# A graph network's edge sort: edges laid on 128 partitions with 157 places each, in place of 125 with 160

## The chip, the cores and the metric

The kernel runs on one core of a Trainium2 chip. The metric is the device time of one execution in microseconds. The kernel before takes 1892.39 us, the median of 3 runs (1889.78 to 1893.02).

## The reference

Four graph layers run one after the other on 625 nodes of 512 features, over the same 20000 edges (source, destination, one of 8 types, a weight, 64 attributes). After each layer the input is added and a layer norm taken. In short:

```python
# layer 0: one matrix per relation and direction, messages summed at the nodes
h_self = input @ W_self.T + b_self
H_all = jnp.einsum('rod,nd->rno', W_rel, input) + b_rel[:, None, :]
agg = segment_sum(H_all[rel, tails], heads) + segment_sum(H_all[rel + R, heads], tails)
# layer 1: low rank product, messages weighted by edge_weight and summed by edge
output = segment_sum(support[edge_col] * edge_val[:, None], edge_row) + bias
# layer 2: per edge
msg = relu(x[src] + edge_attr @ W_e + b_e);  aggr = segment_sum(msg, dst)
# layer 3: attention over the edges that come in at each node, twice, then an MLP
```

## The kernel before, in words

Everything that works on edges needs them grouped by destination tile and relation. The nodes form 5 tiles of 125 (`NT`, `T`), there are 8 relations, so 40 groups (`G`). A table in HBM, `sorted_rows`, has a row of 68 floats for each place: 64 attributes, source, local destination, weight, and the source as an integer. Each group owns 5 chunks of 128 places there (`CH` is 200 chunks), and 8 chunks more (`CHX` is 208) stay spare.

The sort stage builds that table and, beside it, computes the 17 products of x with a 512x512 matrix that layer 0 needs (`W_self`, then 16 relation matrices `W_rel`). Its parts are these.

- SyncE (`sync_sort`) issues all its loads and stores in one written order on one queue: the four edge lists (L386), x (L387), `W_self` and the first `W_rel` (L388, L389), the edge attributes into `rows` (L390), two more matrices (L392, L394), the store of product 0 (L397), 16 pieces that clear the table from a zeroed `pad` (L407), and then a loop that loads a matrix (L413) and stores a product. In the end it waits for all scatters (L423) and all product stores (L424) and loads the sorted table, tile by tile (L428).
- VectorE (`dve_sort`) turns the lists to floats, makes a key of tile and relation for every edge, a one-hot `hot` over the 40 groups (L788), a running count `rank` in each partition (L796), and after TensorE has summed the counts over the partitions (L515, L516) the place of each edge in the table (L821 to L831). Between them it makes the low part of x (L793).
- GpSimd (`pool_sort`) makes constants, the mask `keep` that restarts the running count at each group (L478), the low parts of the first 3 matrices (`split_rest`, L458), and then issues one indirect DMA for each column of edges (L489): 160 of them, each of which writes 125 rows, one of each partition, to their places. It waits for the places, the attributes (`attr_in`), and the cleared table first (L483 to L486).
- ScalarE rounds the high parts of the matrices (L671, L677) and of x (L652), and copies products out of PSUM (L659), which has to wait until the product before has been stored, as `product` is one buffer. TensorE turns x (L504) and multiplies (L540).

Edge e lies on partition e // 160, at column e % 160 (`EC`). The stages behind (the count of edges from L561, and layers 0 to 3) see only the sorted table. Nothing reorders the instructions: each engine takes them as written.

Of the kernel before, what the change touches and what calls it, by code (L numbers as in the profile page):

```python
# [6 lines left out]
F16 = mybir.dt.float16  # L7
# [13 lines left out]
D = 512  # L21
KD = D // P
E = 20000
EC = E // T
R = 8
G = NT * R
GC = 5
# [14 lines left out]
HALVES = ((0, H0), (H0, N - H0))  # L42
HALVES_P = ((0, 512), (512, NP - 512))
HALVES_B = ((0, 512), (512, N - 512))
TURNS = (4, 4, 4, 4, 3, 3, 3)
T2 = T + 1
PRODUCTS = 1 + 2 * R
# [12 lines left out]
def program(nc, x, src, dst, edge_attr, edge_type, edge_weight, p0, p1, p2, p3, out):  # L60

    with ExitStack() as ctx:
# [18 lines left out]
        def place(name, shape, dt=F32, at=None):  # L81

            size = 1
            for n in shape[1:]:
                size *= n
            if at is None:
                at = last[0]
                last[0] += up(size)
            return nc.alloc_sbuf_tensor_at(name, shape, dt, offset=base_bytes + 4 * at)
# [31 lines left out]
        def view(tensor, at, shape, parts=P):  # L121

            size = 1
            for n in shape:
                size *= n
            v = tensor[0:parts, at:at + size]
            if len(shape) == 2:
                v = v.rearrange("p (a b) -> p a b", b=shape[1])
            return v

        def two_banks(b, parts, n=N):
# [1 line left out]
            return PS[0:parts, b:b + 2, :].rearrange("p b n -> p (b n)")[:, 0:n]  # L133


        rows = view(annex, 0, [EC, ROW], T)
        hot = place("hot", [T, G, EC], F16, arena_at)
        keep = place("keep", [T, G, EC], F16, arena_at + G * EC // 2)
        rank = view(arena, G * EC, [G, EC], T)
        past = view(arena, 0, [CH, G], 1)  # L140
        (src_f, dst_f, typ_f, wgt, tile, key, dst_l, slot_f, lo_f, hi_f) = [
            view(pairs, n * EC, [EC], T) for n in range(10)]
        (src_i, dst_i, typ_i, slot_i, lo_i, hi_i, pos_i) = [
            view(pairs, n * EC, [EC], T).bitcast(I32) for n in range(10, 17)]
        (cnt, chunks_f, upto, start, base, ones_g) = [view(pairs, 17 * EC + n * G, [G]) for n in range(6)]
        chunks_i = view(pairs, 17 * EC + 6 * G, [G]).bitcast(I32)
        group_no = xT[:, 0:G]
        chunk_no = xT[0:1, G:G + CH]
        group_f = xT[0:1, G + CH:G + 2 * CH]
        before = xT[0:T, 600:600 + T]  # L150
        ones_m = xT[0:T, 800:800 + P]
        pad = view(wadj, 0, [CHX // PIECES, ROW])
        crowded = xT[:, 950:951]
        slots_f = xT[:, 960:960 + G]
# [6 lines left out]
        hot_lo = place("hot_lo", [P, 4, P], FR, pairs_at + 64 + 8 * P)  # L161


        x_hi = place("x_hi", [P, KD * N], FR, arena_at + 2 * G * EC)
        x_lo = place("x_lo", [P, KD * N], FR, arena_at + 2 * G * EC + up(KD * N))
        mat_at = arena_at + 2 * G * EC + 2 * up(KD * N)
        mat_hi = place("mat_hi", [P, KD, D], FR, mat_at)
        mat_lo = place("mat_lo", [P, KD, D], FR, mat_at + KD * D)
        mat = (view(arena, mat_at - arena_at + 2 * KD * D, [KD, D]), view(wadj, CHX // PIECES * ROW, [KD, D]))
        product = view(annex, EC * ROW, [NT, D], T)  # L170


        here = place("here", [P, NT, N], FR, annex_at)
# [80 lines left out]

        edges_in = sem("edges_in")
        attr_in = sem("attr_in")
        pad_ready = sem("pad_ready")
        cleared = sem("cleared")
        x_in = sem("x_in")
# [122 lines left out]


        def sync_sort(sp):
            for tile_to, row in ((src_i, src), (dst_i, dst), (typ_i, edge_type), (wgt, edge_weight)):
                sp.dma_start(tile_to, row.rearrange("(p c) -> p c", p=T)).then_inc(edges_in, 16)  # L386
            sp.dma_start(xN[0:T, :, :], x.rearrange("(t p) d -> p t d", p=T)).then_inc(x_in, 16)  # L387
            sp.dma_start(mat[0], p0["W_self"]).then_inc(mat_in[0], 16)  # L388
            sp.dma_start(mat[1], p0["W_rel"][0]).then_inc(mat_in[1], 16)  # L389
            sp.dma_start(rows[:, :, 0:EA], edge_attr.rearrange("(p c) e -> p c e", p=T)).then_inc(attr_in, 16)  # L390
            sp.wait_ge(mat_lo_ready, KD)
            sp.dma_start(mat[0], p0["W_rel"][1]).then_inc(mat_in[0], 16)  # L392
            sp.wait_ge(mat_lo_ready, 2 * KD)
            sp.dma_start(mat[1], p0["W_rel"][2]).then_inc(mat_in[1], 16)  # L394
            def store(i):
                sp.wait_ge(product_out, emptied(i, NT - 1))
                sp.dma_start(products[ds(i, 1)].rearrange("a (t p) d -> p (a t) d", p=T), product  # L397
                             ).then_inc(product_stored, 16)

            store(0)  # L400

            sp.wait_ge(pad_ready, 1)
            piece = CHX // PIECES * ROW
            for n in range(PIECES):
                if n == PIECES // 4:
                    store(1)
                sp.dma_start(table_p[:, n * piece:(n + 1) * piece],  # L407
                             pad.rearrange("p c e -> p (c e)")).then_inc(cleared, 16)

            def load_matrix(i, j):  # L410

                sp.wait_ge(mat_lo_ready, (i - 1) * KD)
                sp.dma_start(mat[j], p0["W_rel"][ds(i - 1, 1)].rearrange("a p k o -> p (a k) o")).then_inc(mat_in[j], 16)  # L413


            with sp.Fori(0, R - 2) as pair:
                for j in range(2):
                    load_matrix(pair * 2 + 4 + j, j)
                    store(pair * 2 + 2 + j)
            load_matrix(PRODUCTS - 1, 0)  # L420
            for i in range(PRODUCTS - 3, PRODUCTS):
                store(i)
            sp.wait_ge(scattered, 16 * EC)  # L423
            sp.wait_ge(product_stored, 16 * (PRODUCTS + 1))  # L424

            with sp.Fori(0, NT) as t:
                sp.wait_ge(sorted_in, t * 16 + 16)
                sp.dma_start(annex[:, ds(t * TC * ROW, TC * ROW)],  # L428
                             table_p[:, ds(t * TC * ROW, TC * ROW)]).then_inc(sorted_in, 16)
# [31 lines left out]
        def pool_sort(pool):  # L461
# [12 lines left out]
                            pattern=[[-1, P]], channel_multiplier=1).then_inc(consts, 1)  # L474

            g.affine_select(out=before, in_=before, compare_op=ALU.is_gt, fill=0.0, base=0,
                            pattern=[[1, T]], channel_multiplier=-1).then_inc(consts, 1)
            g.memset(keep[:, :, :], 1.0).then_inc(g_step, 1)  # L478
            pool.wait_ge(g_step, 3)
            g.memset(keep[:, :, 0:1], 0.0).then_inc(keep_ready, 1)  # L480
            for i in range(BY_POOL):
                split_rest(pool, g, i, i % 2)
            pool.wait_ge(slots_ready, 1)  # L483
            pool.wait_ge(rows_ready, 1)
            pool.wait_ge(attr_in, 16)
            pool.wait_ge(cleared, 16 * PIECES)  # L486

            for c in range(EC):
# [19 lines left out]
        def pe_sort(pe):  # L508
            pe.wait_ge(consts, 6)
            pe.wait_ge(x_in, 16)  # L510
            transposes(xN)
            pe.wait_ge(x_split, 1)
            multiply(pe, 0, 0, first=True)
            pe.wait_ge(ranked, 1)
            nc.tensor.matmul(PS[0:T, 7, 0:G], before, cnt[0:T, :], start=True, stop=True)  # L515
            nc.tensor.matmul(PS[:, 7, G:2 * G], ones_m, cnt[0:T, :], start=True, stop=True).then_inc(prefixed, 1)  # L516
            with pe.Fori(0, R) as pair:
                for j in range(2):
                    multiply(pe, pair * 2 + 1 + j, 1 - j)
            pe.wait_ge(product_out, emptied(PRODUCTS - 1, NT - 1))  # L520
# [246 lines left out]
        def dve_sort(dve):  # L767
            v = nc.vector

            def step(ins):  # L770
                link(dve, ins)

            v.memset(pad, 0.0).then_inc(v_step, 1)
            v_steps[0] += 1
            dve.wait_ge(v_step, v_steps[0])
            v.memset(pad[:, :, DSTL:DSTL + 1], -1.0).then_inc(pad_ready, 1)
            step(v.memset(ones_g, 1.0))
            dve.wait_ge(edges_in, 64)
            v.tensor_copy(src_f, src_i)
            v.tensor_copy(dst_f, dst_i)  # L780
            step(v.tensor_copy(typ_f, typ_i))
# [1 line left out]
            for t in range(2, NT):  # L783
# [1 line left out]
            step(v.scalar_tensor_tensor(out=key, in0=tile, scalar=float(R), in1=typ_f, op0=ALU.mult, op1=ALU.add))  # L785
            step(v.scalar_tensor_tensor(out=dst_l, in0=tile, scalar=-float(T), in1=dst_f, op0=ALU.mult, op1=ALU.add))
            dve.wait_ge(consts, 6)
            step(v.tensor_tensor(hot[:, :, :], key.unsqueeze(1).broadcast_to([T, G, EC]),  # L788
                                 group_no[0:T, :].unsqueeze(2).broadcast_to([T, G, EC]), ALU.is_equal))
            dve.wait_ge(xt_ready, NT)  # L790
            for b in range(NT):
                at = slice(b * 4 * T, (b + 1) * 4 * T)
# [2 lines left out]
            dve.wait_ge(keep_ready, 1)  # L795
            step(v.tensor_tensor_scan(rank.rearrange("p g c -> p (g c)"), keep[:, :, :].rearrange("p g c -> p (g c)"),  # L796
                                      hot[:, :, :].rearrange("p g c -> p (g c)"), 0.0, ALU.mult, ALU.add))
            v.tensor_copy(cnt[0:T, :], rank[:, :, EC - 1:EC].rearrange("p g a -> p (g a)")).then_inc(ranked, 1)
            for col, what in ((SRC, src_f), (DSTL, dst_l), (WGT, wgt)):
                v.tensor_copy(rows[:, :, col:col + 1], what.unsqueeze(2))  # L800
            v.tensor_copy(rows[:, :, SRCI:SRCI + 1].bitcast(I32), src_i.unsqueeze(2)).then_inc(rows_ready, 1)
# [13 lines left out]
            step(v.tensor_scalar(start, start, float(P), None, ALU.mult))  # L815
            step(v.tensor_tensor(start, start, slots_f, ALU.subtract))
            step(v.scalar_tensor_tensor(out=start, in0=start, scalar=crowded, in1=slots_f, op0=ALU.mult, op1=ALU.add))
            step(v.tensor_tensor(base[0:T, :], start[0:T, :], PS[0:T, 7, 0:G], ALU.add))
            step(v.tensor_scalar(base[0:T, :], base[0:T, :], -1.0, None, ALU.add))

            step(v.tensor_tensor(rank, rank, base[0:T, :].unsqueeze(2).broadcast_to([T, G, EC]), ALU.add))  # L821
            step(v.tensor_tensor(rank, rank, hot[:, :, :], ALU.mult))
            step(v.tensor_reduce(slot_f, rank.rearrange("p g c -> p c g"), X, ALU.add))

            step(v.tensor_copy(slot_i, slot_f))
            v.tensor_scalar(lo_i, slot_i, P - 1, None, ALU.bitwise_and)
# [999 lines left out]
```

## Time and profile before

| | |
|---|---|
| median of 3 runs | 1892.39 us |
| span of the profiled execution | 1876.7 us, 24233 instructions |
| PE, PEld, DVE, ACT, POOL busy | 82%, 57%, 48%, 39%, 24% |
| chain that ended last, by engine | PE 59%, POOL 12%, DMA 8%, DVE 8%, issue 7%, SPq 3%, ACT 2% |
| largest line of that chain | POOL sorted_rows L489, 11% |
| software_dynamic DMA queue (issued by GpSimd) | 23920 packets, 58.85 MB, 11.7% of 16 engines |
| hardware_dynamic DMA queue (issued by SyncE) | 52765 packets, 116.04 MB, 18.1% |

The profile is of one execution; its own time is shown as its span, from the first to the last instruction. The median of the timed runs is 15.7 us longer than that span. "Busy" shares are averages over stages with different limits; the sort stage is roughly the first 403 us of the span. In the chain, "issue" is time in which the engine waited for nothing that the profile shows, and an engine's name with a q is its queue of instructions. The DMA share is the mean busy share of the core's 16 DMA engines: 0.31 is 5 engines of 16 kept busy.

### The profile page before, as it was taken

Reading aid. Unit: us, or ns where it says so; the run is one execution under the profiler, and the core shown is the slowest. Engines: PE = TensorE matmul, PEld = TensorE weight load, DVE = VectorE, ACT = ScalarE, POOL = GpSimd, SP = SyncE. Lnnn points to the kernel's source line nnn. Section 1 sums busy time; section 2 is a strip of 40 time slices with the busy share of each in tenths; the row PEclk is TensorE's granted clock in tenths of the full one; section 3 lists DMA queues with packets and bytes.
Section 4 is the critical chain, followed back from the end, with each engine's and each line's share of the span. In section 5 each row is a group of like instructions: output and inputs, shape, how many; then the busy total and the mean of one; then the engine's idle time right before and its main releaser. Section 6 shows DMA issues by size and latency. Waiting matters only on the chain.

```text
span 1876.7 us, 24233 instructions
## 1 busy us (share of the span) xinstructions
PE 1538.4 (82%) x6434; PEld 1076.6 (57%) x6434; DVE 897.1 (48%) x1881; ACT 730.0 (39%) x1619; POOL 451.5 (24%) x394
## 2 busy tenths in 40 slices
PE   3468888729999799997399999988498988999594
PEld 3356666518888688885255555565355656466361
DVE  7601111116666766674598888821213331333604
ACT  1123223217777543441266666623213542155210
POOL 6127667730000100000266666610000000000000
PEclk9778999859999899998699999999699998999797
DMA  4465455333000133323376666700302000200000
GB/s 124 157 231 153 145 160 160 108 115 126 0 0 0 43 122 118 115 95 113 108 206 198 199 194 202 198 10 0 117 0 101 1 0 0 89 0 0 1 1 27
DMA packets 76723, 175.35 MB, mean 93 GB/s; under 512 B 14064, under 2 KB 27876, under 8 KB 72333
## 3 DMA queue, kind: packets, MB, share of 16 engines
q1 hardware_dynamic: 52765, 116.04, 18.1%
q0 software_dynamic: 23920, 58.85, 11.7%
q8 instruction: 18, 0.29, 0.1%
q14 instruction: 20, 0.16, 0.0%
HBM read 137.68 MB, written 37.00 MB: 93 GB/s over the span
## 4 chain that ended last, share of the span: by engine, by line
PE 59%; POOL 12%; DMA 8%; DVE 8%; issue 7%; SPq 3%; ACT 2%; DVEq 0%; ACTq 0%; POOLq 0%; PEldq 0%
POOL sorted_rows L489 11%; PE PS L627 10%; PE PS L568 7%; PE PS L1524 4%; PE PS L1503 4%; PE PS L1478 4%; PE PS L1489 4%; PE PS L561 4%; DMA arena<-x_plus_b_e,xT 3%; PE PS L1512 3%; PE PS L1185 3%; PE PS L1190 2%; PE PS L1252 2%; PE PS L1562 2%; PE PS L1555 2%
## 5 line engine op out<-in xcount | busy, mean ns | idle before, releaser
L1134 POOL DMA_INDIRECT arena<-x_plus_b_e,xT x203 | 201.4, 992 | 379.1 <-DMA xT<-sorted_rows 290.3
L489 POOL DMA_INDIRECT sorted_rows<-annex,pairs x160 | 199.8, 1249 | 99.7 <-issue 99.7
L540 PE MATMUL PS<-mat_hi,x_hi 128*125 128x512 f32 x340 | 145.3, 427 | 76.9 <-ACT annex L659 44.4
L1338 DVE TENSOR_TENSOR arena<-PS,arena 128x512 f32<-128x512 f32 x203 | 140.1, 690 | 35.4 <-PE PS L1177 13.2
L561 PE MATMUL PS<-hot_src,hot_dst 128*125 128x512 f32 (+1 forms) x400 | 101.7, 335 | 56.7 <-DVE hot_src L869 56.7
L540 PE MATMUL PS<-mat_lo,x_hi 128*125 128x512 f32 x340 | 142.6, 419 | 0.0
L540 PE MATMUL PS<-mat_hi,x_lo 128*125 128x512 f32 x340 | 141.6, 416 | 0.0
L1588 ACT ACTIVATE arena<-arena 125x625 f32<-125x625 f32 x80 | 65.4, 817 | 178.9 <-DVE arena L1676 178.9
L1672 DVE CUSTOM_DVE_ANT_0 arena<-PS,pairs 125x625 f32<-125x625 f32 x80 | 64.6, 808 | 142.3 <-PE PS L1503 141.9
L540 PEld LDWEIGHTS PS<-mat_hi,x_hi 128*125 128x125 f32 x340 | 68.0, 200 | 102.0 <-ACT annex L659 51.1
L1176 PE MATMUL PS<-w_e_hi,attr_t 128*128 128x512 f32 x203 | 123.4, 608 | 0.0
L700 ACT ACTIVATE hot_hi<-hot_dst,w_hi 128x125 fp32r<-128x125 f32 x200 | 80.3, 402 | 94.9 <-DVE hot_src L869 51.6
L1185 PE MATMUL PS<-arena,hot_dst 128*125 128x512 f32 x200 | 108.9, 626 | 0.0
L869 DVE TENSOR_SCALAR hot_src<-node_f,annex 128x626 fp32r<-128x626 f32 x200 | 107.8, 539 | 0.2 <-issue 0.2
L568 PE MATMUL PS<-hot_src,hot_hi 128*125 128x512 f32 (+1 forms) x400 | 102.1, 336 | 1.8 <-ACT hot_lo L700 1.7
L1503 PE MATMUL PS<-arena 128*125 128x512 f32 (+1 forms) x320 | 100.2, 436 | 2.0 <-DVE annex L1661 2.0
L568 PE MATMUL PS<-hot_src,hot_lo 128*125 128x512 f32 (+1 forms) x400 | 101.2, 334 | 0.0
L561 PEld LDWEIGHTS PS<-hot_src,hot_dst 128*125 128x125 f32 x400 | 59.4, 188 | 67.3 <-DVE hot_src L869 58.2
L1524 PE MATMUL PS<-arena 125*128 125x512 f32 (+1 forms) x320 | 97.6, 432 | 0.0
L1478 PE MATMUL PS<-xT,annex 128*128 128x313 f32 (+1 forms) x256 | 71.6, 443 | 14.1 <-DMA annex<-in_L_bs 13.4
L1281 ACT ACTIVATE msg_hi<-arena 128x512 fp32r<-128x512 f32 x101 | 63.9, 633 | 48.4 <-DVE arena L1338 48.2
L868 DVE TENSOR_SCALAR hot_dst<-node_f,annex 128x125 fp32r<-128x125 f32 x200 | 57.2, 286 | 52.8 <-PE PS L568 51.1
(225 smaller groups left out, 3105.3 us busy)
## 6 DMA issues: line engine op xcount, KB each, us to landing
x_times_w<-annex SPq DMA_DIRECT2D x17, 1250.0 KB
arena<-x_times_w SPq DMA_DIRECT2D x17, 1250.0 KB
wadj<-in_L_W_rel SPq DMA_DIRECT2D x8, 1024.0 KB, 16.5
arena<-in_L_W_rel SPq DMA_DIRECT2D x8, 1024.0 KB, 16.5
annex<-in_L_W SPq DMA_DIRECT2D x4, 2048.0 KB, 9.9
sorted_rows<-wadj SPq DMA_DIRECT2D x16, 442.0 KB, 6.6
xT<-sorted_rows SPq DMA_DIRECT2D x103, 68.0 KB
annex<-sorted_rows SPq DMA_DIRECT2D x5, 1360.0 KB, 5.9
```

Source lines behind the costliest of these rows:

```text
L489: g.indirect_dma_start(out=table, out_offset=bass.IndirectOffsetOnAxis(ap=pos_i[:, c:c + 1], axis=0), in_=rows[:, c, :], in_offset=None).t ...
L540: mm = nc.tensor.matmul(PS[0:T, bank_of(j, t), :], a[:, at:at + T], b[:, k, :], start=(k == 0 and n == 0), stop=(k == KD - 1 and n == 2))
L561: mm(PS[0:T, bank + at // 512, 0:n], hot_dst[:, c % 4, 0:T], hot_src[:, c % 4, at:at + n], start=(i == 0), stop=(i == GC - 1))
L568: ins = mm(PS[0:T, 4 + at // 512, 0:n], part[:, c % 4, 0:T], hot_src[:, c % 4, at:at + n], start=(c == 0 and part is hot_hi), stop=(c == T ...
L627: mm = t_.matmul(PS[0:T, t, :], edges, part[:, k, :], start=False, stop=(k == NT - 1 and part is h_lo[side]), skip_group_check=True)
L1134: g.indirect_dma_start(out=x_src[:, j, :], out_offset=None, in_=xb_rows, in_offset=bass.IndirectOffsetOnAxis(ap=row_buf[:, j, SRCI:SRCI + ...
L1176: t_.matmul(PS[:, edge_bank(j), :], attr_t[:, j % 4, :], w_e_hi[:, :], start=True, stop=False)
L1185: ins = t_.matmul(PS[0:T, bank, :], hot_dst2[:, j % 4, 0:T].bitcast(F32), msg[:, j // 2 % 2, :], start=alone, stop=alone, skip_group_check ...
L1338: v.tensor_tensor(msg_in[:, j % 4, :], PS[:, edge_bank(j), :], x_src[:, j, :], ALU.add).then_inc(msg_sum, 1)
L1478: mm = t_.matmul(PS[:, use % 8, 0:n], w_qkvs[w][:, k, m * P:(m + 1) * P], xTk[:, k, at:at + n], start=(k == 0), stop=(k == KD - 1))
L1503: mm = t_.matmul(PS[0:T, n % 2 * 2 + at // 512, 0:m], q_t[h % 2][:, h // 2, t * T:(t + 1) * T], k_t[:, h // 2, at:at + m], start=True, sto ...
L1524: mm = t_.matmul(PS[:, 6 + at // 512, 0:m], val[:, st, h * P:(h + 1) * P], probs_t[:, h % 2, st * N + at:st * N + at + m], start=(h % 2 == ...
```

## The change

`EC` becomes 157 and the edges lie on all 128 partitions: 127 full ones with 157 edges, and the last with `LAST`, 61. The 96 places left on the last partition get a relation number of 320 (`NO_TYPE`), which no group has, and their place in the table is computed as 25600 plus the column, in the spare chunks. Each load of edges becomes two, of 127 partitions and of the last one. VectorE presets the lists, and GpSimd zeroes the attributes of the last 32 partitions from column 61 on; SyncE waits for both ahead of the loads that overwrite them.

```diff
-EC = E // T
+EC = -(-E // P)
+LAST = E - (P - 1) * EC
...
+NO_TYPE = G * R
...
         def sync_sort(sp):
+            sp.wait_ge(tail_set, 2)
+            whole = (P - 1) * EC
             for tile_to, row in ((src_i, src), (dst_i, dst), (typ_i, edge_type), (wgt, edge_weight)):
-                sp.dma_start(tile_to, row.rearrange("(p c) -> p c", p=T)).then_inc(edges_in, 16)
+                sp.dma_start(tile_to[0:P - 1, :], row[0:whole].rearrange("(p c) -> p c", c=EC)).then_inc(edges_in, 16)
+                sp.dma_start(tile_to[P - 1:P, 0:LAST], row[whole:E].rearrange("(p c) -> p c", c=LAST)).then_inc(edges_in, 16)
...
-            sp.dma_start(rows[:, :, 0:EA], edge_attr.rearrange("(p c) e -> p c e", p=T)).then_inc(attr_in, 16)
+            sp.wait_ge(tail_cleared, 1)
+            sp.dma_start(rows[0:P - 1, :, 0:EA], edge_attr[0:whole, :].rearrange("(p c) e -> p c e", c=EC)).then_inc(attr_in, 16)
+            sp.dma_start(rows[P - 1:P, 0:LAST, 0:EA], edge_attr[whole:E, :].rearrange("(p c) e -> p c e", c=LAST)
+                         ).then_inc(attr_in, 16)
...
             g.memset(keep[:, :, 0:1], 0.0).then_inc(keep_ready, 1)
+            pool.wait_ge(keep_ready, 1)
+            g.memset(rows[P - 32:P, LAST:EC, 0:EA], 0.0).then_inc(tail_cleared, 1)
+            pool.wait_ge(tail_cleared, 1)
             for i in range(BY_POOL):
                 split_rest(pool, g, i, i % 2)
             pool.wait_ge(slots_ready, 1)
             pool.wait_ge(rows_ready, 1)
-            pool.wait_ge(attr_in, 16)
+            pool.wait_ge(attr_in, 32)
...
         def dve_sort(dve):
+            for whole, value in ((src_i, 0), (dst_i, 0), (typ_i, NO_TYPE)):
+                ins = v.memset(whole, value)
+            ins.then_inc(tail_set, 1)
+            v.memset(wgt, 0.0).then_inc(tail_set, 1)
...
-            dve.wait_ge(edges_in, 64)
+            dve.wait_ge(edges_in, 128)
...
             step(v.tensor_reduce(slot_f, rank.rearrange("p g c -> p c g"), X, ALU.add))
+
+            step(v.tensor_scalar(src_f, node_f[:, 0:EC], float(CH * P), None, ALU.add))
+            step(v.scalar_tensor_tensor(out=typ_f, in0=typ_f, scalar=float(NO_TYPE), in1=src_f, op0=ALU.is_equal, op1=ALU.mult))
+            step(v.tensor_tensor(slot_f, slot_f, typ_f, ALU.add))
```

The rest of the diff gives the sort's operands 128 partitions and 157 columns, and moves the buffers behind them.

On SyncE, at the start of the program, the queue of transfers is this before (`pairs` holds the edge lists, `xN` x, `arena` and `wadj` the matrices, `annex` the rows with the attributes; the last numbers are partitions and what lies on each):

```order
L386 DMA pairs_51<-in_src 125x160
L386 DMA pairs_51<-in_dst 125x160
L386 DMA pairs_51<-in_edge_type_8 125x160
L386 DMA pairs_51<-in_edge_weight 125x160
L387 DMA xN_49<-in_x 125x5x512
L388 DMA arena_55<-in_L0_W_self 128x2048
L389 DMA wadj_52<-in_L0_W_rel 128x2048
L390 DMA annex_57<-in_edge_attr_64 125x160x64
L392 DMA arena_55<-in_L0_W_rel 128x2048 [waits mat_lo_ready]
```

and this after the change, from the second edge list on:

```order
L394 DMA pairs_51<-in_dst 127x157
L395 DMA pairs_51<-in_dst 1x61
L394 DMA pairs_51<-in_edge_type_8 127x157
L395 DMA pairs_51<-in_edge_type_8 1x61
L394 DMA pairs_51<-in_edge_weight 127x157
L395 DMA pairs_51<-in_edge_weight 1x61
L396 DMA xN_49<-in_x 125x5x512
L397 DMA arena_55<-in_L0_W_self 128x2048
L398 DMA wadj_52<-in_L0_W_rel 128x2048
L400 DMA annex_57<-in_edge_attr_64 127x157x64 [waits tail_cleared]
L401 DMA annex_57<-in_edge_attr_64 1x61x64
L404 DMA arena_55<-in_L0_W_rel 128x2048 [waits mat_lo_ready]
```

The order of the transfers stays. The five that carried 125 partitions of edges are now ten, of 127 partitions and of 1, and x and the matrices are cut as before.

On GpSimd, from the mask `keep` to the end of the scatters, before:

```order
L478 MEMSET keep 125x6400
L480 MEMSET keep 125x40
L458 TENSOR_TENSOR mat_lo<-arena,mat_hi 128x512 x4
L458 TENSOR_TENSOR mat_lo<-wadj,mat_hi 128x512 x4
L458 TENSOR_TENSOR mat_lo<-arena,mat_hi 128x512 x4
L489 DMA sorted_rows<-annex,pairs 26624x68 x160
```

and after:

```order
L490 MEMSET keep 128x6280
L492 MEMSET keep 128x40
L494 MEMSET annex 32x96x64
L470 TENSOR_TENSOR mat_lo<-arena,mat_hi 128x512 x4
L470 TENSOR_TENSOR mat_lo<-wadj,mat_hi 128x512 x4
L470 TENSOR_TENSOR mat_lo<-arena,mat_hi 128x512 x4
L504 DMA sorted_rows<-annex,pairs 26624x68 x157
```

One memset of 32 partitions comes in ahead of the low parts, and there are 157 scatters (of 128 rows) for 160 (of 125).

## Rows read from the trace of the kernel before

**Rows 1.** Chain of waits, 0 to 620 us: start, duration, what.

```profile
7.01 17.79 DMA wadj<-in_L_W_rel
...
54.01 24.09 SPq L392
...
78.62 18.51 DMA x_times_w<-annex
...
128.53 1.36 POOL sorted_rows L489
...
399.83 2.98 DMA sorted_rows<-annex,pairs
```

**Rows 2.** SyncE's queue in order of time: start, duration, line, transfer.

```profile
7.63 1.01 SPq L390 DMA_DIRECT2D annex<-in_edge_attr  x1
43.90 34.21 SPq L392 DMA_DIRECT2D arena<-in_L_W_rel  x1
```

**Rows 3.** Busy time by stretch, then granted TensorE clock, DMA share and GB/s.

```profile
25.00:76.00 51.00, 32.50 (x124) 25.25 (x124) 45.00 (x29) 7.35 (x13) 23.38 (x8) 0.88 0.32 93
80.00:84.00 4.00, 0.00 (x0) 0.00 (x0) 2.27 (x8) 1.23 (x3) 0.53 (x1) 0.50 1.04 424
```

**Rows 4.** DMA queues, 25 to 76 us: packets, MB, share of 16 engines.

```profile
q1 hardware_dynamic: 1152, 4.72, 32.0%
```

**Rows 5.** DMA queues, 2.5 to 5 us.

```profile
q1 hardware_dynamic: 435, 0.27, 35.1%
```

**Rows 6.** DMA queues, 355 to 358 us.

```profile
q1 hardware_dynamic: 166, 0.34, 31.3%
```

**Rows 7.** DVE, PE and ACT in order of time, sort stage.

```profile
1.08 0.80 DVE L773 MEMSET wadj<- 128x884 f32 x1 [0.94 <-PEq L1814]
...
5.75 2.65 DVE L779 CAST pairs<-pairs 125x160 f32<-125x160 int32 x1 [3.69 <-DMA pairs<-in_edge_weight]
...
25.07 3.02 DVE L793 TENSOR_TENSOR x_lo<-PS,x_hi 128x500 fp32r<-128x500 f32 x5 [7.25 <-ACT x_hi L652]
...
82.20 0.24 DVE L831 CAST pairs<-pairs 125x160 int32<-125x160 f32 x1
...
19.95 4.40 PE L504 MATMUL PS<-ident,xN 125*128 125x125 f32 x20 [19.95 <-DMA xN<-in_x]
```

**Rows 8.** POOL in order of time.

```profile
2.88 5.43 POOL L478 MEMSET keep<- 125x6400 f16 x1
...
25.57 18.30 POOL L458 TENSOR_TENSOR mat_lo<-arena,mat_hi 128x512 fp32r<-128x512 f32 x4 [16.92 <-ACT mat_hi L677]
...
197.61 1.20 POOL L489 DMA_INDIRECT sorted_rows<-annex,pairs  x1 [8.64 <-issue]
199.11 1.18 POOL L489 DMA_INDIRECT sorted_rows<-annex,pairs  x1 [0.30 <-issue]
...
265.15 1.19 POOL L489 DMA_INDIRECT sorted_rows<-annex,pairs  x1 [7.84 <-issue]
...
331.53 1.19 POOL L489 DMA_INDIRECT sorted_rows<-annex,pairs  x1 [6.25 <-issue]
...
395.35 1.19 POOL L489 DMA_INDIRECT sorted_rows<-annex,pairs  x1 [2.71 <-issue]
```

**Rows 9.** GpSimd's gathers of layer 2, line L1134: durations in ns, and one pause.

```profile
L1134 POOL DMA_INDIRECT arena<-x_plus_b_e,xT x203: 940/947/1392, 917.7 to 1217.8; - x102
...
1086.36 0.94 POOL L1134 DMA_INDIRECT arena<-x_plus_b_e,xT  x1 [2.01 <-issue]
```

**Rows 10.** What SyncE's queue waited for, 0 to 420 us: total, times, longest.

```profile
SPq L426 <- DMA sorted_rows<-annex,pairs: 20.3, 1, 20.3
SPq L424 <- DMA x_times_w<-annex: 14.2, 1, 14.2
```

**Rows 11.** ACT and SyncE's queue around one product.

```profile
162.89 0.30 SPq L397 DMA_DIRECT2D x_times_w<-annex  x1
...
177.51 2.54 ACT L659 COPY annex<-PS 125x512 f32<-125x512 f32 x5 [5.75 <-DMA x_times_w<-annex]
```

More of the change, by code:

```diff
@@ L133, in two_banks @@
             return PS[0:parts, b:b + 2, :].rearrange("p b n -> p (b n)")[:, 0:n]
[L136 to L139, printed above, removed]
+        rows = view(annex, 0, [EC, ROW])
+        hot = place("hot", [P, G, EC], F16, arena_at)
+        keep = place("keep", [P, G, EC], F16, arena_at + up(G * EC // 2))
+        rank_at = 2 * up(G * EC // 2)
+        rank = view(arena, rank_at, [G, EC])
         past = view(arena, 0, [CH, G], 1)
         (src_f, dst_f, typ_f, wgt, tile, key, dst_l, slot_f, lo_f, hi_f) = [
-            view(pairs, n * EC, [EC], T) for n in range(10)]
+            view(pairs, n * EC, [EC]) for n in range(10)]
         (src_i, dst_i, typ_i, slot_i, lo_i, hi_i, pos_i) = [
-            view(pairs, n * EC, [EC], T).bitcast(I32) for n in range(10, 17)]
+            view(pairs, n * EC, [EC]).bitcast(I32) for n in range(10, 17)]
         (cnt, chunks_f, upto, start, base, ones_g) = [view(pairs, 17 * EC + n * G, [G]) for n in range(6)]
@@ L149, in program @@
         group_f = xT[0:1, G + CH:G + 2 * CH]
-        before = xT[0:T, 600:600 + T]
-        ones_m = xT[0:T, 800:800 + P]
+        before = xT[:, 600:600 + P]
+        ones_m = xT[:, 800:800 + P]
         pad = view(wadj, 0, [CHX // PIECES, ROW])
@@ L161, in program @@
         hot_lo = place("hot_lo", [P, 4, P], FR, pairs_at + 64 + 8 * P)
-        x_hi = place("x_hi", [P, KD * N], FR, arena_at + 2 * G * EC)
-        x_lo = place("x_lo", [P, KD * N], FR, arena_at + 2 * G * EC + up(KD * N))
-        mat_at = arena_at + 2 * G * EC + 2 * up(KD * N)
+        sort_end = up(rank_at + G * EC)
+        x_hi = place("x_hi", [P, KD * N], FR, arena_at + sort_end)
+        x_lo = place("x_lo", [P, KD * N], FR, arena_at + sort_end + up(KD * N))
+        mat_at = arena_at + sort_end + 2 * up(KD * N)
         mat_hi = place("mat_hi", [P, KD, D], FR, mat_at)
@@ L169, in program @@
         mat = (view(arena, mat_at - arena_at + 2 * KD * D, [KD, D]), view(wadj, CHX // PIECES * ROW, [KD, D]))
-        product = view(annex, EC * ROW, [NT, D], T)
+        product = view(annex, up(EC * ROW), [NT, D], T)
         here = place("here", [P, NT, N], FR, annex_at)
@@ L256, in program @@
         attr_in = sem("attr_in")
+        tail_set = sem("tail_set")
+        tail_cleared = sem("tail_cleared")
         pad_ready = sem("pad_ready")
@@ L476, in pool_sort @@
             g.affine_select(out=before, in_=before, compare_op=ALU.is_gt, fill=0.0, base=0,
-                            pattern=[[1, T]], channel_multiplier=-1).then_inc(consts, 1)
+                            pattern=[[1, P]], channel_multiplier=-1).then_inc(consts, 1)
             g.memset(keep[:, :, :], 1.0).then_inc(g_step, 1)
@@ L514, in pe_sort @@
             pe.wait_ge(ranked, 1)
-            nc.tensor.matmul(PS[0:T, 7, 0:G], before, cnt[0:T, :], start=True, stop=True)
-            nc.tensor.matmul(PS[:, 7, G:2 * G], ones_m, cnt[0:T, :], start=True, stop=True).then_inc(prefixed, 1)
+            nc.tensor.matmul(PS[:, 7, 0:G], before, cnt, start=True, stop=True)
+            nc.tensor.matmul(PS[:, 7, G:2 * G], ones_m, cnt, start=True, stop=True).then_inc(prefixed, 1)
             with pe.Fori(0, R) as pair:
@@ L787, in dve_sort @@
             dve.wait_ge(consts, 6)
-            step(v.tensor_tensor(hot[:, :, :], key.unsqueeze(1).broadcast_to([T, G, EC]),
-                                 group_no[0:T, :].unsqueeze(2).broadcast_to([T, G, EC]), ALU.is_equal))
+            step(v.tensor_tensor(hot[:, :, :], key.unsqueeze(1).broadcast_to([P, G, EC]),
+                                 group_no.unsqueeze(2).broadcast_to([P, G, EC]), ALU.is_equal))
             dve.wait_ge(xt_ready, NT)
@@ L797, in dve_sort @@
                                       hot[:, :, :].rearrange("p g c -> p (g c)"), 0.0, ALU.mult, ALU.add))
-            v.tensor_copy(cnt[0:T, :], rank[:, :, EC - 1:EC].rearrange("p g a -> p (g a)")).then_inc(ranked, 1)
+            v.tensor_copy(cnt, rank[:, :, EC - 1:EC].rearrange("p g a -> p (g a)")).then_inc(ranked, 1)
             for col, what in ((SRC, src_f), (DSTL, dst_l), (WGT, wgt)):
@@ L817, in dve_sort @@
             step(v.scalar_tensor_tensor(out=start, in0=start, scalar=crowded, in1=slots_f, op0=ALU.mult, op1=ALU.add))
-            step(v.tensor_tensor(base[0:T, :], start[0:T, :], PS[0:T, 7, 0:G], ALU.add))
-            step(v.tensor_scalar(base[0:T, :], base[0:T, :], -1.0, None, ALU.add))
-            step(v.tensor_tensor(rank, rank, base[0:T, :].unsqueeze(2).broadcast_to([T, G, EC]), ALU.add))
+            step(v.tensor_tensor(base, start, PS[:, 7, 0:G], ALU.add))
+            step(v.tensor_scalar(base, base, -1.0, None, ALU.add))
+            step(v.tensor_tensor(rank, rank, base.unsqueeze(2).broadcast_to([P, G, EC]), ALU.add))
             step(v.tensor_tensor(rank, rank, hot[:, :, :], ALU.mult))
             step(v.tensor_reduce(slot_f, rank.rearrange("p g c -> p c g"), X, ALU.add))
+            step(v.tensor_scalar(src_f, node_f[:, 0:EC], float(CH * P), None, ALU.add))
+            step(v.scalar_tensor_tensor(out=typ_f, in0=typ_f, scalar=float(NO_TYPE), in1=src_f, op0=ALU.is_equal, op1=ALU.mult))
+            step(v.tensor_tensor(slot_f, slot_f, typ_f, ALU.add))
             step(v.tensor_copy(slot_i, slot_f))
```

## The prediction

> **What bounds the kernel now.** I read the chain of waits first. In the sort stage it runs from the first matrix loads through SyncE's queue into GpSimd's scatters at 128.53 us and leaves them at 399.83, 2.98 us before the last one lands [rows 1]. So the whole stage is bound by what comes ahead of the first scatter, and then by 160 scatters.
>
> What comes ahead is a load. SyncE's queue in order of time shows the attribute load issued at 7.63 us, and behind it the load of the second relation matrix, whose issue alone takes 34.21 us, to 78.11 [rows 2]. The chain has 24.09 us of that [rows 1]. The windows say why: from 25 to 76 us the DMA share is 0.32 at 93 GB/s, and in the stretch behind, with matrices of 128 partitions in flight, 1.04 at 424 GB/s [rows 3]. 0.32 of 16 engines is 5. The 125-partition attribute load keeps 5 engines busy, the matrix behind it has to wait for it, and at the first column it fills about 56 us. So I ask of each transfer in the diff how many engines carry it.
>
> The rows give a pattern for that: 125 partitions, 5 engines [rows 3, 4]; stores of products, again 125 partitions, 31.3%, 5 engines [rows 6]; the edge lists, 125 partitions, 35.1%, 5 to 6 engines [rows 5]; 128 partitions, all 16 [rows 3]. 5 is the largest number up to 16 that divides 125, and 16 divides 128. The change cuts the loads into 127 partitions and 1. 127 is prime. By this pattern it goes on one engine.
>
> No row here shows a transfer of 127 partitions. The Trainium skill, DMA: Bandwidth & Descriptors, section on why a DMA increments its semaphore by 16, says the number of engines is the largest one up to 16 that divides the slowest dimension of both sides, and names 127 partitions as a case of one engine; by it the sum below stands, and without it I would give the pattern above the same place at a somewhat lower chance.
>
> **The change part by part.**
>
> The attribute load. In rows 4, 32.0% of 16 engines over 51 us is 261.1 us of engine time for 4.72 MB: 18.08 GB/s an engine, 227 ns for each of 1152 packets of 4 KB. The whole load, 5.12 MB on 5 engines, is 56.6 us, and as the next matrix is issued to its end at 78.11, it lies at about 23 to 80 us. Now 127x157 rows of 256 B, 5.104 MB, at 18.08 GB/s on one engine: 282.3 us. The 61 rows behind them, 0.016 MB, 0.9 us. Difference: 283.2 - 56.6 = +226.6 us. From both sides: one engine alone has less competition, so at best the rate of the product stores, 0.34 MB in 15.0 us of engine time, 22.7 GB/s [rows 6], 225 us (+169); at worst packets that stop at a partition's end, 10 of them for 157 rows as for 160, 1270 packets of 227 ns, 288 us (+232). I take +226.6, the row of the same rows of 256 B.
>
> The edge lists. In rows 5, 0.351 x 16 x 2.5 us is 14.0 us for 435 packets, 32.3 ns each. Four lists of 125 packets on 5 engines are 3.2 us; 4 x 128 packets on one are 16.5 us: +13.3 us on the engine that x's first share, the matrices' first shares and the attributes queue on. x behind them is a fifth of 625 packets, 125 of 90 ns [rows 6], 11.3 us, where before it shared with the matrices from about 5.9 us until it released TensorE at 19.95 [rows 7], 14.1 us. So between +10.5 and +13.3 us; I take +12. Four presets on VectorE ahead of the first issue, 157 columns each where 884 took 0.80 us [rows 7], are 0.6 us; with the later start, +1 us. The attributes then start at 23 + 13 = 36 us.
>
> Work covered by this load. GpSimd's memset of 96 x 64 floats is near the 5.43 us of the mask's 6400 [rows 8], so SyncE may issue the attributes at about 15 us, when that one engine is still busy with the lists: nothing. If that cover were gone it would be 6 us. x arrives some 11 us later, and with it the transposes, the low part of x, the running count and products 0 and 1. VectorE's lists come at about 19 in place of 5.75 us [rows 7]; it had 7.25 us idle ahead of the low part of x, which moves too. The places were ready at 82.4 us [rows 7] and would be at some 95 us, with three more small operations; they are needed after 320. All of that, and the 2% saved on the wide operations, lies under the attribute load. It costs nothing and gains nothing.
>
> What the attributes hold up. SyncE's next matrix cannot be issued before they drain, as now [rows 2], so products 2 to 16, the clearing and the scatters all move. From the end of the attributes at about 80 us to the first scatter there are 48.7 us (matrices, store of product 0 at 78.62 with its 18.51 us, clearing [rows 1]), and none of it changes. First scatter: 128.5 + 1 + 12 + 226.6 = 368 us, +240.
>
> The scatters. One with 125 rows takes 1.18 to 1.20 us and 0.30 to the next [rows 8]. Four times there is a pause, 8.64, 7.84, 6.25 and 2.71 us, 25.4 in all, each after 39 scatters (counted between these rows). The gathers, the only GpSimd transfers here with 128 rows, take 0.94 to 0.95 us and show one pause like this, 2.01 us ahead of the 114th [rows 9]. If 125 rows go 25 to an engine and 128 rows 8, and each transfer takes one place more, then 39 x 26 = 1014 and 113 x 9 = 1017: the same space filled. So with 128 rows I expect one or two pauses and 157 x 1.25 = 196 us, plus 5: about 201 in place of 271. At worst the pace and the pauses stay: 157 x 1.49 + 24 = 258. But the stage's other half then decides. The last product store landed 20.3 us before SyncE's wait for the scatters ended [rows 10], so no more than 20.3 us comes out of faster scatters. Even at 1.49 us a scatter with one pause of 5 us, 239 us against 254 to the last store, it is that. I take -20.3. With pace and pauses as now, it is 3 x 1.49 and one pause, some -10; at the very least -4.5.
>
> The products. A cycle is a store that lands 14.6 us after its issue and then 2.5 us of copies [rows 11]; scatters spread over 16 engines may make it shorter, down to the 11.3 us of its own packets. I leave it at 0, with -28 at the low end (14 products by 2 us) as ScalarE waits for the store in each.
>
> The Trainium skill, Trainium Kernel Development and Optimization, Best Practices, asks to tile always to 128 partitions. On GpSimd, the rows of the gathers agree (0.95 us for 128 rows against 1.19 for 125 [rows 8, 9]); for the loads, the sum would hold only if they were cut to 128.
>
> **The sum.** +1 + 12 + 226.6 - 20.3 = +219.3 us. On the profiled span, 1876.7 + 219.3 = 2096 us; the timed median is 15.7 us above the span now, and I carry that: 1892.4 + 219.3 = 2111.7 us, rounded 2112.
>
> **The rivals.**
>
> A. The 127 partitions are spread over all 16 engines, 8 to each. Then the attributes take 56.6 x 5/16 = 17.7 us, 39 less; lists and x are no slower; the scatters give up to 20.3. Result 1892 - 39 - 20 = 1833 us, faster. For it: the cut of 128 partitions does use 16. Against it: 125 partitions would spread as well that way and keep to 5. It decides as soon as a 127-row transfer gets 3 engines or more: 3 engines need 94 us, +38, less the 20 and some of the products' gain. 6%.
>
> B. One engine, but the others' transfers pass it. Matrices and products go on during the load, and only the scatters wait: from 320 us on, 201 us, to 524, in place of 403: +121, 2013 us. For it: the scatters' attributes are all that is needed late, and 15 engines are idle. Against: a matrix of 128 partitions has a share on the busy engine, and now its issue does not end before the attributes do [rows 2]. 6%.
>
> C. One engine, and the scatters gain no more than their count, -4.5: 2128 us. For it: the gathers differ in direction and size, so their pace may not carry over. Against: the pauses' count fits rows on an engine. 12%; within the range.
>
> **How the numbers follow.** The forecast holds 70%, with a spread of its own from 2084 (products quicker by 28) to 2117 (packets that stop at partition ends). C holds 12% and with such packets reaches 2133. An engine that alone runs at the stores' rate, 57 us less, would give 2055; 5%. B and A hold 6% each, no change 1%. The range takes in the forecast and C with some us on both sides for the start, and of the quicker engine a part. Range 2070 to 2138. A measurement here tells some 0.2%, 4 us, from no change. Faster 6% (A), same 1%, slower 93%.
>
> **What would show it.** The DMA share of the profile should stand at 0.06 for over 280 us, at 18 GB/s, from about 36 to 320 us. SyncE's issue of the second relation matrix should take until about 318. The first scatter starts near 368, takes 0.95 to 1.2 us, with one pause of some us near the 114th, and the wait that ends last before the sorted rows are loaded is one for a product store. TensorE stands still from some 90 to 325 us. The stages behind should be as long as now. I am wrong if the share stands at 0.3 or above during the attributes (A), or if products are made during them (B).

## The result: 2095.86 us, 1.108 times the kernel before

| | before | changed |
|---|---|---|
| timed median | 1892.7 us (1889.78 to 1896.69, 4 runs) | 2095.86 us (2093.94 to 2098.62, 4 runs) |
| ratio | | 1.1083, 95% interval 1.1057 to 1.1108 |
| span of the profiled execution | 1876.7 us | 2093.7 us |
| sorted table ready to load | 403.18 us | 607.84 us |

The changed kernel is 203 us slower, and the sort stage is 204.7 us longer. Its page, in 40 slices of 52 us, shows where:

```profile
PE   2400005789959999799974999998949897989694
...
DMA  2000006545532000233332766663030200020000
GB/s 75 19 18 18 18 18 236 172 164 167 167 140 109 0 0 0 80 119 116 116 109 90 203 200 199 203 200 87 0 105 0 90 1 1 0 80 0 0 0 24
```

From the second slice to the sixth only 18 or 19 GB/s move, and from the third to the sixth TensorE stands still. SyncE's queue (start, duration, line, transfer) names what they are:

```profile
21.64 0.89 SPq L400 DMA_DIRECT2D annex<-in_edge_attr  x1
22.57 297.03 SPq L401 DMA_DIRECT2D annex<-in_edge_attr  x1
319.65 0.81 SPq L404 DMA_DIRECT2D arena<-in_L_W_rel  x1
```

Compare this with [rows 2]. The small transfer of the last partition is issued behind the one of 127 partitions, and its issue takes 297.03 us, until the large one has drained. The relation matrix that was issued at 43.90 before now goes at 319.65. A window of that stretch (busy time of PE, PEld, DVE, ACT, POOL; granted clock; DMA share; GB/s) and its packets, to compare with [rows 3, 4]:

```profile
60.00:300.00 240.00, 21.02 (x90) 16.54 (x88) 32.50 (x30) 4.08 (x7) 4.00 (x4) 0.55 0.08 18
...
q1 hardware_dynamic: 17000, 4.35, 8.0%
```

17000 rows of 256 B in 240 us are one each 14.1 ns. Before, a packet was 16 rows and took 227 ns, 14.2 ns a row, on each of 5 engines. The pace of an engine is the same; there is one of them for five. (The share is 0.08 where one engine in 16 is 0.0625, as packets of 18 ns start every 14.1 and overlap.)

The scatters, on GpSimd, and the waits of SyncE's queue in the sort stage (total, times, longest):

```profile
L504 POOL DMA_INDIRECT sorted_rows<-annex,pairs x157: 954/958/1356, 370.2 to 575.3; - x157
...
520.29 1.03 POOL L504 DMA_INDIRECT sorted_rows<-annex,pairs  x1 [5.21 <-issue]
...
SPq L409 <- ACT annex L674: 175.2, 15, 14.9
...
SPq L436 <- DMA x_times_w<-annex: 11.3, 1, 11.3
```

Compared with [rows 8, 10], a scatter takes 0.958 us in place of 1.19, with one pause in place of four, and the wait that ends last is for a product store, no longer for the scatters.

### The profile page after: what moved, and what is told of

The parts are those of the page before. It is cut to its first block, busy times and chain, and to the rows that moved or that the text cites. A ratio compares the mean times of both kernels' runs of the same rounds, so it can differ in the third digit from the quotient of the medians.

```text
span 2093.7 us, 24244 instructions
## 1 busy us (share of the span) xinstructions
PE 1543.1 (74%) x6434; PEld 1081.4 (52%) x6434; DVE 897.4 (43%) x1888; ACT 729.5 (35%) x1619; POOL 408.0 (19%) x392
## 4 chain that ended last, share of the span: by engine, by line
PE 50%; DMA 17%; SPq 16%; DVE 8%; issue 4%; ACT 3%; POOL 1%; DVEq 0%; ACTq 0%; POOLq 0%; PEldq 0%
SPq L401 14%; DMA x_times_w<-annex 11%; PE PS L642 9%; PE PS L583 7%; PE PS L1501 3%; PE PS L576 3%; DMA arena<-x_plus_b_e,xT 3%; PE PS L1512 3%; PE PS L1547 3%; PE PS L1526 3%; PE PS L1535 2%; PE PS L1208 2%; PE PS L1275 2%; PE PS L1585 2%; PE PS L1578 2%
## 5 line engine op out<-in xcount | busy, mean ns | idle before, releaser
L504 POOL DMA_INDIRECT sorted_rows<-annex,pairs x157 | 153.6, 978 | 78.8 <-issue 52.5
L470 DVE TENSOR_TENSOR mat_lo<-wadj,mat_hi 128x512 fp32r<-128x512 f32 x28 | 19.3, 693 | 338.7 <-PE PS L555 254.3
L576 PE MATMUL PS<-hot_src,hot_dst 128*125 128x512 f32 (+1 forms) x400 | 105.9, 347 | 32.8 <-DVE hot_src L892 32.8
L686 ACT CAST mat_hi<-arena 128x512 fp32r<-128x512 f32 x32 | 19.8, 630 | 315.0 <-DMA arena<-in_L_W_rel 271.9
L583 PE MATMUL PS<-hot_src,hot_hi 128*125 128x512 f32 (+1 forms) x400 | 106.4, 348 | 1.1 <-ACT hot_lo L715 0.8
```

The source lines that it names most:

```text
L504: g.indirect_dma_start(out=table, out_offset=bass.IndirectOffsetOnAxis(ap=pos_i[:, c:c + 1], axis=0), in_=rows[:, c, :], in_offset=None).t ...
L576: mm(PS[0:T, bank + at // 512, 0:n], hot_dst[:, c % 4, 0:T], hot_src[:, c % 4, at:at + n], start=(i == 0), stop=(i == GC - 1))
L583: ins = mm(PS[0:T, 4 + at // 512, 0:n], part[:, c % 4, 0:T], hot_src[:, c % 4, at:at + n], start=(c == 0 and part is hot_hi), stop=(c == T ...
```

## The experiments

All kernels below are timed against the kernel before, with 4 to 10 executions each, but for the one on 127 rows, which is a single execution. A cut changes only into which transfers the same bytes go; the waits on the semaphores are raised to match.

**The attributes alone cut otherwise.** The changed kernel, with one edit:

```diff
-            sp.dma_start(rows[0:P - 1, :, 0:EA], edge_attr[0:whole, :]...)
+            for a, b in ((0, 112), (112, 127)):
+                sp.dma_start(rows[a:b, :, 0:EA], edge_attr[a * EC:b * EC, :]...)
```

> The changed kernel with only the attribute load cut otherwise: 112 partitions, 15 and 1, in place of 127 and 1. Theory (a transfer is carried by as many engines as the largest number up to 16 that divides its partitions, each at 18.1 GB/s): the load takes 7 x 157 rows at 14.1 ns = 15.5 us on 16 engines and 2.2 us on 15, 18 in place of 280 us. SyncE's store of product 0 then no longer waits for the attributes but for the low parts of the second matrix, at 69 us, so that about 248 us of the 280 come back: 1848 us. Rival (the time comes from the extra transfer for the last partition, whose issue took 297 us): 2096 us, as this transfer stays.

Measured: 1848.67 us, 0.9753 of the kernel before (0.971 to 0.9796), 247 us less than the changed kernel. So the whole loss, and more, is in how one transfer is cut. The rival falls: the transfer of the last partition is still there, and its issue takes 4.54 us. But one part of the theory missed. SyncE's queue, the DMA row from 45 to 60 us, and two windows behind it:

```profile
21.64 43.30 SPq L401 DMA_DIRECT2D annex<-in_edge_attr  x2
65.00 4.54 SPq L402 DMA_DIRECT2D annex<-in_edge_attr  x1
...
q1 hardware_dynamic: 1387, 2.47, 107.2%
...
60.00:65.50 5.50, 5.50 (x18) 4.26 (x18) 3.70 (x3) 0.38 (x1) 3.53 (x3) 0.69 0.29 76
67.00:71.00 4.00, 4.00 (x21) 3.29 (x20) 1.88 (x5) 2.39 (x5) 1.32 (x2) 1.00 1.40 76
```

16 engines move 165 GB/s together, 10.3 each, not 18.1 each. Their packets hold 7 rows (2.47 MB in 1387). From 60 us on a share of 0.29, about 5 engines, is left with the 112 partitions; that these are the five that x with its 125 partitions had kept busy is my reading, not shown. The 15 partitions come behind them in packets of one row, and with a share of 1.40 they too move only 76 GB/s. So the load goes from about 30 to about 73 us, some 43 us where I expected 18. The time came out as forecast because the load was not what the chain waited for: the low parts of the second matrix, which I had taken as the bound, were ready at 71.11 us and let the store of product 0 go at 73.18, and the scatters need the attributes only at 122.66.

**Two engines.** The attributes cut into 122, 5 and 1 partitions.

> The changed kernel with the attribute load cut into 122, 5 and 1 partitions; 122 is 2 times a prime. Theory: 2 engines, share 0.16 (as the packets show), 61 x 157 x 14.1 ns = 135 us, and 2 us for 5 partitions: 145 us less than the changed kernel, 1951 us. Rival (anything but 127 spreads well): about 1848 us.

Measured: 1956.95 us, 1.0323 (1.0279 to 1.0367). From 60 to 150 us:

```profile
60.00:150.00 90.00, 22.24 (x91) 17.40 (x89) 32.77 (x30) 4.08 (x7) 4.29 (x4) 0.61 0.16 37
...
q1 hardware_dynamic: 12750, 3.26, 15.9%
```

Share and bandwidth are twice those of 127 partitions. 122 is neither small nor much unlike 127; its largest divisor up to 16 is 2. With 1 engine at 18 GB/s, 2 at 37 and 5 at 93 [rows 3], the engine's pace is constant and the divisor sets their number. The sorted table is ready at 468.58 us, 139.3 earlier than in the changed kernel (forecast 145).

**Lists alone.** The changed kernel with each edge list cut into 112, 15 and 1, the attributes left on 127.

> The changed kernel with only the four edge lists cut into 112, 15 and 1 partitions; the attributes stay on 127. Theory: the lists take 4 in place of 16.5 us of the first engine, x releases TensorE some 11 us earlier than 35.3, the attributes start and end 12 us earlier, all moves with them: 2095.9 - 12 = 2084 us. Rival (the later start is covered by the attribute load): 2096.

Measured: 2089.62 us, 6.2 less. TensorE gets x at 22.91 us in place of 35.27 and the first scatter starts at 357.95 in place of 370.19, both 12 us earlier as expected; the sorted table is ready 11.1 us earlier, at 596.79. The stages behind, which no edit touches, took 5 us more in this profile (1491.1 against 1485.9 us). With the other cuts of the changed kernel they took 1484.5 to 1490.9 us, so 5 us is within what they vary by, and its cause is open. The rival falls: almost nothing of the later start is covered.

**Both cut.**

```diff
-                sp.dma_start(tile_to[0:P - 1, :], row[0:whole]...)
+                for a, b in ((0, 112), (112, 127)):
+                    sp.dma_start(tile_to[a:b, :], row[a * EC:b * EC]...)
```

> The changed kernel with the attribute load and the four lists cut into 112, 15 and 1 partitions. Theory: as attr16, and the lists take some 4 us in place of 16.5, x releases TensorE at about 21 in place of 35.3 us: 1848 - 13 = 1835 us, faster than the kernel before (1892.7). The scatters keep about 0.96 us each with one pause. Rival (the wait for the presets or the memset of the last rows costs the start): x still at over 30 us, 1848.

Measured: 1840.01 us, 0.9712 (0.9671 to 0.9754). x reaches TensorE at 24.56 us, the first scatter starts at 110.73, and the sorted table is ready at 349.18, 258.7 us earlier than in the changed kernel. SyncE's last wait is again 11.3 us for a product store.

**The old layout with the attributes cut.** The kernel before, 125 partitions of 160, cut into 112 and 13.

> The kernel before (125 partitions of 160) with the attribute load cut into 112 and 13 partitions. Theory: 56.6 us of load become 18, the DMA share is 1.0 in it, but of the 38 us only about 21 come back, as product 1 then bounds the store behind it (TensorE ends it at 76 us): 1872 us. The scatters still take 1.19 us with a pause after each 39. Rival (all of the load is on the path): 1854 us. Rival (the engine count isn't set by the cut): 1893 us.

Measured: 1870.24 us, 0.9871 (0.9826 to 0.9916). Scatters took 1.19 us and paused four times, each after 39, as before, and SyncE's last wait was for them. The new layout with the attributes alone cut takes 1848.67 us, 22 us less. That is not yet the scatters' part of the change, as the lists on one engine cost the new layout its start: its first scatter is at 122.66 us, here at 109.86. From the first scatter to the sorted table it is 239.2 us there and 274.4 here, so the scatters' part is 35 us, held down by the product stores.

**The product stores.** The kernel with both cut, and:

```diff
-                sp.dma_start(products[ds(i, 1)].rearrange("a (t p) d -> p (a t) d", p=T), product
-                             ).then_inc(product_stored, 16)
+                to = products[ds(i, 1)].rearrange("a (t p) d -> p (a t) d", p=T)
+                for a, b in ((0, 112), (112, 125)):
+                    sp.dma_start(to[a:b], product[a:b]).then_inc(product_stored, 16)
```

(with the waits on that semaphore doubled).

> both16 with the product stores, too, cut into 112 and 13 partitions. The wait that ends last before the sorted rows are loaded is now for a product store (11.3 us), and a cycle is 16.4 us: 13.8 to the store's landing and 2.5 of copies. Theory: the store lands in some 6 us, a cycle is TensorE's 14.3 us and a little, 15 cycles give back 27 us, until the scatters bind again at about 11 + 17 us: 1840 - 27 = 1813 us. Rival (the store's landing is bound by the queue or by HBM, not by its 5 engines): 1840.

Measured: 1796.08 us, 0.9501 (0.9465 to 0.9537): faster than both kernels, by 96.6 and 299.8 us. Two copies of a product in a row, on ACT, and the queue's waits up to 306 us:

```profile
200.18 3.29 ACT L677 COPY annex<-PS 125x512 f32<-125x512 f32 x5
...
214.06 3.29 ACT L677 COPY annex<-PS 125x512 f32<-125x512 f32 x5
...
SPq L441 <- DMA sorted_rows<-annex,pairs: 11.3, 1, 11.3
SPq L439 <- DMA x_times_w<-annex: 5.8, 1, 5.8
```

A cycle is 13.9 us, the copy no longer waits for the store before, and the scatters bind again. I missed by 17 us. 13 of them are the start, which I had left where it was: the first two stores land sooner too, and the first scatter starts at 97.94 in place of 110.73.

**The layout by itself.** The same cuts of lists, attributes and stores, in the layout of before.

> The kernel before (125 partitions of 160 places) with lists, attributes and product stores all cut into 112 and 13 partitions: stores16 without the change under study. Theory: the first scatter starts near 98 us as there, but a scatter of 125 rows goes on 5 engines and takes 1.49 us a step with four pauses, 160 of them 271 us in place of 204.7 for the 157 of stores16: 1796 + 66 = 1862 us. Rival (the stores were the bound, and the layout gives little): about 1800 us.

Measured: 1852.1 us, 0.9795 (0.9765 to 0.9826). The first scatter starts at 96.90 us and SyncE waits 69.8 us for the scatters after the products are stored. So with lists, attributes and stores cut alike, 128 partitions in place of 125 save 56 us. The idea of the change holds; its transfers undid it.

**Scatters of 127 rows.** The kernel with both cut, and `pos_i[0:127, ...]` and `rows[0:127, ...]` in the scatter; the last partition's 61 edges are left out.

> both16 with each scatter writing 127 rows in place of 128; the last partition's 61 edges are left out of the table. Theory (the space that a pause marks holds some 1017 entries, a scatter takes its rows on one engine and one more, and 127 rows go on one engine): 128 entries a scatter, a pause after each 7, some 22 pauses. Rows on one engine: 127 x 272 B at the store's rate of 22.7 GB/s are 1.5 us, so the pace itself holds. Rival (GpSimd's transfers spread over all 16 engines whatever the rows): one pause, 0.96 us each, as with 128.

Measured: 2189.74 us in one execution. GpSimd in order of time, and all scatters:

```profile
109.87 2.72 POOL L506 DMA_INDIRECT sorted_rows<-annex,pairs  x1 [27.05 <-issue]
...
127.56 2.55 POOL L506 DMA_INDIRECT sorted_rows<-annex,pairs  x1 [0.30 <-issue]
137.65 2.54 POOL L506 DMA_INDIRECT sorted_rows<-annex,pairs  x1 [7.54 <-issue]
...
L506 POOL DMA_INDIRECT sorted_rows<-annex,pairs x157: 2543/2547/5522, 109.9 to 696.9; - x157
```

Seven scatters, a pause, seven more: 22 pauses in all, as expected. That the pace holds was wrong: 2.547 us each. A scatter also lands later, a median of 7.2 us after its issue in place of 4.4. The three times lie on a line. If rows on the busiest engine are 8, 25 and 127 (for 128, 125 and 127 rows), GpSimd takes 0.958, 1.187 and 2.547 us, which is 0.85 us and 13.4 ns a row; and pauses come after 113, 39 and 7 scatters, with one entry more than the rows for each scatter 113 x 9 = 1017, 39 x 26 = 1014 and 7 x 128 = 896 entries, and in each case one scatter more would be 1024 or above (1026, 1040, 1024). One row less in a transfer, and it costs GpSimd 2.7 times as much. That the rows fall on 16, 5 and 1 engines in this way fits both the times and the pauses, but it is worked out from them: which engine each scatter uses, the runs do not show.

**The kernel before, profiled again.**

> The kernel before, unedited, profiled a second time. Its timed median lay 15.7 us above the span of its one profile; in the five kernels profiled since, the execution's own time is 1 to 2 us above its span. If the one profile was of a quick execution, the span of this one is near 1890 us, and its own time 1 to 2 us above it. Rival (the kernel before really spends 15 us outside its span): span 1877 us again, with an own time near 1892.

Measured: 1891.91 us (0.9994, 0.9971 to 1.0017), span 1888.6 us of an execution of 1890.34 us. So the kernel spends 2 us outside its span, not 15.7: the one profile I had was of a quicker execution. Such a one came up again among the ten of this run, with 1878.58 us.

## Why the prediction was right, and which terms were off

The forecast was 2112 us, in a range of 2070 to 2138; measured 2095.86. The rise was 203.2 us against +219.3: the products gave 16.5 us that the sum had at nothing, and the start cost 2.3 more. By its steps:

- *One engine for 127 partitions.* Right, shown by the window with 18 GB/s and by the cuts into 122 and 112. The rule of the Trainium skill (DMA: Bandwidth & Descriptors, section on why a DMA increments its semaphore by 16), the largest number up to 16 that divides the slowest dimension of both sides, agrees with the traces for 1, 2 and 5 engines, with 18, 37 and 93 GB/s.
- *The attribute load, +226.6.* First scatter at 370.19 against 128.53, +241.7; less the later start of 15.3 (x at 35.27 in place of 19.95) it is +226.4. This is a difference and not the load's own time; 127 x 157 rows of 14.1 ns are 281 us, where the sum had 282.3.
- *The start, +13.* It was 15.3 (14.0 against the second profile of the kernel before, where x comes at 21.24). The lists came at 19.37 us as forecast. x came 15.9 us behind them, where the sum had 11.3 as if x had its engine to itself; before it was 14.2, shared with the matrices.
- *Covered work: nothing.* Right. The memset took 5.21 us and ended at 13.8, ahead of the issue at 21.64; the places were ready at 98.8, long before 370.
- *The scatters, -20.3.* Right in cause and cap: 0.958 us, one pause, 205 us from the first to the last, and the product stores end the stage.
- *The products, 0.* This is the step that was mis-sized; -28 was its low end. From the first scatter to the last wait it is 237.6 us against 254 to the last product store before, -16.5. A cycle fell from 17.5 to 16.4 us, by ten cycles each: stores are issued from 144.68 to 319.99 us before, and from 386.37 to 549.94 now. That the scatters set this is shown by the run with 127 rows in them, where ten cycles, from 147.90 to 376.88 us, are 22.9 each in place of 16.4 with both cut; that they do so because store and scatters share engines is my reading. I left it at the nearest row although [rows 11] showed that each cycle waited for that store.
- *The time around the span, 15.7 us.* Not a property of the kernel, as the second profile shows. By spans the forecast was +219.3 and came +217.0, which is luck: the sort stage gave 204.7, and the other 12.4 lie in the stages behind it, which the change does not touch.

10 of these 12.4 us are in the stage that counts edges. Windows of it, before, before again, and changed:

```profile
411.00:660.00 249.00, 225.73 (x1268) 192.48 (x1269) 174.58 (x446) 171.00 (x460) 5.34 (x2) 0.96 0.12 44
```

```profile
411.00:670.00 259.00, 237.24 (x1266) 201.96 (x1267) 173.88 (x442) 170.04 (x458) 5.34 (x2) 0.91 0.11 41
```

```profile
616.00:875.00 259.00, 236.71 (x1264) 201.29 (x1265) 174.00 (x444) 171.04 (x460) 5.34 (x2) 0.91 0.11 42
```

The same work takes 10 us more at a granted clock of 0.91 than at 0.96. From the sorted table to the end, the first profile has 1473.5 us, the second of the same kernel 1486.4, the changed one 1485.9. What made the clock 0.96 once is open.

Of the rivals, B falls: only products 0 and 1, whose matrices were in already, were made during the load, and TensorE stood still from 81.0 to 327.21 us. C falls, as the scatters gained. A falls by the 18 GB/s. Transfers over 16 engines are what the cuts make by hand: 1840 us for both, where I had 1833, though I had the load at 17.7 us and it took some 43 in the run with the attributes cut.

## What to carry to other kernels

Before a tile's partition count changes, write down for each transfer the largest number up to 16 that divides it: 128 gives 16, 125 gives 5, 127 gives 1, and a large transfer on one engine holds all behind it on its queue. Here a remainder did far better cut the other way round, as 112, 15 and 1, than as 127 and 1. And read a DMA share as a number of engines first (0.31 is 5 of 16): it shows such a transfer, and here it pointed at product stores worth another 44 us.

## What the runs showed of the hardware that I had not expected

- Loads of 256-byte rows: some 18 GB/s for an engine while 1, 2 or 5 work, but 165 GB/s for all 16, 10.3 each, with packets of 7 rows. From 5 to 16 engines the load gained a factor 1.8 and not 3.2. With packets of one row, the 15 partitions moved 76 GB/s at a share of 1.40, no more than 5 engines with packets of 16 rows (93).
- The time GpSimd itself spends on an indirect transfer does not grow with its rows: 128 cost 0.958 us, 125 cost 1.187 and 127 cost 2.547. It fits 13.4 ns for each row on the busiest engine, if 16, 5 and 1 engines carry them.
- A transfer of 127x157 pieces had packets of one row (256 B), where 125x160 had packets of 16 rows, at the same time for a row (14.1 and 14.2 ns on an engine).
